# A graph network and expert layer on one core: four stages rewritten (block search, input projection, second projection, last normalisation)

## Chip, cores and metric

The program runs on one core of a Trainium2 chip. The metric is the device time of one execution in microseconds (us). The kernel before takes 2443.0 us, the median of three runs (2442.7 to 2443.2).

## What is computed

Node features `x` are 6250 rows of 256 values; an edge list of 206250 pairs (`src`, `dst`), sorted by `dst`, joins them. The reference does two graph convolutions and then a layer of 16 experts:

```python
def _gcn_conv(z, W, b, row, col, n):
    norm = _gcn_norm(row, col, n)              # 1/sqrt(deg[row]) * 1/sqrt(deg[col])
    h = z @ W
    return segment_sum(h[row] * norm[:, None], col, n) + b

z = batchnorm(relu(_gcn_conv(layernorm(x), W0, b0, row, col, n)), g0, bt0)
z = batchnorm(relu(_gcn_conv(z, W1, b1, row, col, n)), g1, bt1)
x = x + z                                      # self loops are added to the edge list in both
# then: layernorm, gate, the two best of 16 experts, y = xn + weighted sum,
x = x + ((y - mean(y)) / sqrt(var(y) + EPS) * gamma + beta)
```

## The kernel before

Nodes are handled in 49 tiles of 128 (`NT`); each tile is 64 units of 2 nodes, and each unit owns a block of up to 128 edge slots, the last two of them self loops. The kernel turns the edge list into a dense matrix of edge counts, 49 by 49 tiles, and multiplies it with `h`. Its stages run one after the other, each inside its own `nc.Block`, which all engines leave before the next begins. Inside a block each engine runs its own list of instructions in order and waits on semaphores. These stages matter here:

**Edge stage** (`edge_stage`, lines 94 to 329). `dst` and `src` are loaded as 123 rows of 1664 numbers and a last part row. DVE packs both into one code per edge, `dst << 13 | src` (line 234), and SP stores the codes in DRAM (line 150). Then the place where each block begins is searched in two levels. First, the heads of all 1664 rows of 128 edges are spread over all partitions by a product with ones (lines 230 and 313) and compared with the number of each of 7 x 128 windows of 8 nodes (line 239). POOL gathers one row of 128 codes for each window (line 202, seven gathers of 128 rows); DVE counts in it (line 245), POOL gathers 384 codes from there (line 206, seven gathers), and DVE counts those below the first node of each of the four blocks (line 255). Then POOL gathers the codes of the blocks (line 211, 28 gathers). For each of the seven groups of windows, DVE splits the codes into the source's low seven bits and a key (source's high bits times two plus the node in the block), eight instructions count the edges of each node (line 286), and TensorE transposes keys and low bits (lines 320 and 326), which ACT and DVE copy to `m.loT` and `m.keyT` with the block index moved innermost (lines 174 and 263). At the end the number of counted edges is compared with the number expected; two flags, `GOOD` and `BAD`, say which of two ways the convolutions go. `BAD` takes a general way, edge by edge (`any_degrees`, `any_sums`).

**Parameter and degree stages** (`parameter_stage`, `dis_stage`). SP loads six small vectors. The degrees, stored in DRAM by the edge stage, are read back tile by tile, ACT takes the root, DVE the reciprocal, TensorE transposes, and DVE copies the result to `m.dis`. `any_degrees` follows, whose body is skipped when `GOOD` is set.

**Input stage** (`input_stage`). For each of 49 tiles: load `x` (SP), statistics, root on ACT, reciprocal and normalisation on DVE, two transposes on TensorE, a copy by ACT to `lhs`, a product with `W0`, scaling by `m.dis` on ACT into `hf`, and on DVE a rounded high part and the rest, both kept in `m.h` (`project_hi`, `project_lo`). The engines' lists are written out so that a step handles tile t in its first operations and tiles t - 1 to t - 4 in the later ones. The load of tile 48, which has 106 rows, waits for a memset on DVE (line 532).

**Build stage** (`build_stage`) makes one-hot matrices from `m.keyT` and `m.loT`, the counts from them, and the first convolution. **Project stage** (`project_stage`) is the second product: for each tile a load of `z`, half of the normalisation on ACT (line 1088) and half on DVE (line 1111), the product, and again the scaling on ACT and both parts on DVE. It has two buffers for `lhs`, two for the product and two for `hf`. **Product stage**: the second convolution.

**Combine stage** (`combine_stage`, lines 1864 to 1968) handles 25 pairs of tiles: SP loads two parts `y` of a pair, DVE adds them (line 1925), takes statistics (1940, 1951), ACT takes the root (1960), DVE makes the reciprocal (1935) and the shift, minus mean times reciprocal (1944), ACT normalises two tiles into PSUM (1966), DVE multiplies by `gamma` (1930), POOL adds `x + beta` (1911) and SP stores. The order on ACT is written by hand:

```python
for b in range(NB + 1):
    root(b)        # L1960, waits for the statistics of pair b
    norm(b - 1)    # L1966, waits for the shift of pair b - 1
```

and on DVE, for pair b: sum(b), scaled(b - 2), reciprocal(b - 1), statistics(b), shift(b - 1), aggregate(b).

## Time and profile before

The profiled execution took 2444.16 us; the span from its first to its last instruction is 2442.4 us, so 1.8 us lie around it.

| part of the span | us | what it is |
|---|---|---|
| 0 to 126.7 | 126.7 | edge stage |
| 126.7 to 137.7 | 11.0 | parameters, degrees, the skipped `any_degrees` |
| 137.7 to 226.6 | 88.9 | input stage |
| 226.6 to 1003.2 | 776.6 | build stage and first batch normalisation |
| 1003.2 to 1072.4 | 69.2 | project stage |
| 1072.4 to 2342.4 | 1270.0 | product, gate, routing, experts |
| 2342.4 to 2442.4 | 100.0 | combine stage |

Over the span TensorE is busy 83%, DVE 52%, ACT 45%, POOL 17%; TensorE's granted clock is 0.941 of full speed on average. How to read it: the stages do not overlap, so each has its own limit, and a share over the whole span says nothing on one stage. In the rows further below a line names the time in us at which an instruction starts, its duration, the engine (PE is TensorE, PEld its weight loads), the line of the kernel, output and inputs with shapes, and in brackets how long the engine had been idle and what ended that. A row of a group of instructions gives count, busy time in us and the mean in ns.

### The profile page before, as it was taken

The page shows a single profiled execution, that of the slowest core. Times are in us where ns is not written, and L with a number is a line of the kernel's source. Part 1 is how long each engine was busy: PE and PEld are TensorE (multiplying, and loading weights), DVE is VectorE, ACT ScalarE, POOL GpSimd, SP SyncE. Part 2 cuts the span into 40 slices and gives each one's busy share as a digit, 9 for nine tenths or more (in the row PEclk, how much of TensorE's full clock was granted, in tenths as well). Part 3 has the DMA queues.
Part 4 walks back from the last instruction along what each step waited for, and adds up shares of the span by engine and source line. Part 5 has one row for each costly group of instructions (what it writes and reads, how often), then busy time and mean ns, then how long its engine had stood idle before and what let it go on. Part 6 is the DMA issues. An engine that isn't in the chain of part 4 may idle for free. (4 is left out here: it accounts for less than half of the span.)

```text
span 2442.4 us, 39547 instructions
## 1 busy us (share of the span) xinstructions
PE 2027.5 (83%) x11367; PEld 1544.9 (63%) x11367; DVE 1278.4 (52%) x3230; ACT 1101.0 (45%) x1810; POOL 423.9 (17%) x368
## 2 busy tenths in 40 slices
PE   0267999999999999779999999984527999999920
PEld 0145777777777777458888888863425666666610
DVE  3978677777777777452222222223564444444457
ACT  0245777777777777442322322213512333333323
POOL 1500000000000000000000000002322666666623
PEclk9998999999999999899999999995958999999965
DMA  1223211111111111232222222218683444444455
GB/s 48 53 68 122 95 62 61 61 56 56 58 61 61 61 61 61 92 106 88 76 83 86 76 91 77 79 38 276 181 210 98 66 66 66 65 65 65 65 152 180
DMA packets 136958, 213.37 MB, mean 87 GB/s; under 512 B 20885, under 2 KB 113476, under 8 KB 136732
## 3 DMA queue, kind: packets, MB, share of 16 engines
q1 hardware_dynamic: 107292, 160.31, 20.1%
q0 software_dynamic: 25168, 40.61, 9.5%
q10 hardware_dynamic: 4400, 11.31, 1.2%
q8 instruction: 42, 0.69, 0.1%
q14 instruction: 56, 0.46, 0.1%
HBM read 124.35 MB, written 94.25 MB: 90 GB/s over the span
## 5 line engine op out<-in xcount | busy, mean ns | idle before, releaser
L748 PE MATMUL sum_ps_b<-h,counts 128*128 128x512 f32 x2401 | 652.8, 408 | 0.0
L1235 PE MATMUL sum_ps_p<-h,wide 128*128 128x512 f32 x2401 | 558.7, 392 | 9.1 <-DVE wide L1169 9.1
L1235 PEld LDWEIGHTS sum_ps_p<-h,wide 128*128 128x128 f32 x2401 | 448.5, 188 | 101.1 <-DVE wide L1169 9.5
L748 PEld LDWEIGHTS sum_ps_b<-h,counts 128*128 128x128 f32 x2401 | 423.3, 189 | 71.5
L771 ACT ACTIVATE counts<-group_ps 128x784 fp32r<-128x784 f32 x392 | 323.8, 826 | 202.0 <-PE group_ps L739 201.9
L701 DVE TENSOR_TENSOR lo_onehot<-iota,loT 128x1024 bf16<-128x1024 f16 x392 | 269.0, 686 | 0.0
L1329 POOL MEMSET gate_w_sb<- 128x256 f32 x1 | 0.3, 311 | 1423.3 <-POOLq L349 1423.3
L739 PEld LDWEIGHTS group_ps<-key_onehot,lo_onehot 128*128 128x128 bf16 x3136 | 177.6, 116 | 101.1 <-issue 83.9
L739 PE MATMUL group_ps<-key_onehot,lo_onehot 128*128 128x98 bf16 x3136 | 228.3, 215 | 5.5 <-DVE lo_onehot L701 5.5
L695 DVE TENSOR_TENSOR key_onehot<-iota,keyT 128x784 bf16<-128x784 f16 x392 | 219.3, 559 | 2.7 <-PE group_ps L739 1.6
L1810 PEld LDWEIGHTS ye_ps<-ew,hidT 128*128 128x128 f32 x912 | 168.7, 190 | 78.7 <-issue 61.0
L1798 PE MATMUL hid_ps<-ew,xeT 128*128 x456 | 218.2, 601 | 0.1
L1810 PE MATMUL ye_ps<-ew,hidT 128*128 x912 | 215.7, 379 | 1.4 <-DVE hidT L1853 1.4
L779 ACT ACTIVATE count_bytes<-counts 128x768 uint8<-128x768 f32 (+1 forms) x245 | 209.9, 858 | 0.0
L1769 POOL DMA_INDIRECT moe_sums<-ye,slot_target x114 | 180.3, 1582 | 132.8 <-DVE ye L1846 132.8
L605 DVE SCALAR_TENSOR_TENSOR z_p<-sum_ps_p,dis,low_p 128x256 f32<-128x256 f32 x49 | 23.7, 484 | 342.2 <-ACT low_p L599 342.2
L1846 DVE SCALAR_TENSOR_TENSOR ye<-ye_ps,token_weight,ye 128x256 f32<-128x256 f32 x114 | 55.1, 484 | 239.4 <-PE ye_ps L1810 239.4
L599 ACT ACTIVATE low_p<-sum_ps_p,dis 128x256 f32<-128x256 f32 x49 | 23.3, 475 | 340.5 <-PE sum_ps_p L1235 340.5
L1853 DVE TENSOR_SCALAR hidT<-hidT_ps,b_columns 128x128 f32<-128x128 f32 x456 | 128.3, 344 | 40.5 <-PE hidT_ps L1788 40.4
L1759 POOL DMA_INDIRECT xe<-token_rows,slot_source x114 | 112.7, 989 | 119.7 <-POOLq L349 58.7
L415 PE MATMUL h_ps<-w_sb,lhs 128*128 128x256 f32 x392 | 109.9, 409 | 20.9 <-ACT lhs L1088 13.7
L1835 ACT ACTIVATE hid<-hid_ps 128x512 f32<-128x512 f32 x114 | 68.1, 597 | 113.7 <-PE hid_ps L1798 113.7
(258 smaller groups left out, 2082.4 us busy)
## 6 DMA issues: line engine op xcount, KB each, us to landing
counts<-count_bytes SPq DMA_DIRECT2D x49, 784.0 KB, 3.3
bytes_in<-counts SPq DMA_DIRECT2D x49, 784.0 KB, 4.4
y_parts<-moe_sums SPq DMA_DIRECT2D x48, 256.0 KB, 3.2
ew<-in_L_ffn_w ACTq DMA_DIRECT2D x2, 4096.0 KB, 29.2
ew<-in_L_ffn_w SPq DMA_DIRECT2D x4, 2048.0 KB, 16.6
moe_sums<-zero_row POOLq DMA_DIRECT2D x1, 6784.0 KB, 26.3
z_t<-zt_b SPq DMA_DIRECT2D x49, 128.0 KB, 1.7
zt_in<-z_t SPq DMA_DIRECT2D x49, 128.0 KB, 2.1
```

The lines of the kernel that those rows point to most:

```text
L695: dve.tensor_tensor(out[:], m.iota2[:, 0:KEYS, :].unsqueeze(1).to_broadcast([P, 4, KEYS, 2]), column.rearrange("p (g c) -> p g c", g=4).un ...
L701: dve.tensor_tensor(out[:], m.iota4[:].unsqueeze(1).to_broadcast([P, 2, P, 4]), column.rearrange("p (g c) -> p g c", g=2).unsqueeze(2).to_ ...
L739: last = pe.matmul(group_ps[q % RING][:, 4 * g + c, 0:KEYS], lo1[q % AHEAD][:, g, :, c], key1[q % AHEAD][:, 2 * g + c // 2, :, c % 2], sta ...
L748: last = pe.matmul(s.sum_ps[1 - r][:], counts[1 - r][:, h, :], m.h[:, h, :, :].rearrange("p a d -> p (a d)"), start=(h == 0), stop=(h == N ...
L771: act.activation(counts[r][:, :, q * 16:(q + 1) * 16].rearrange("p h (v d) -> p h v d", d=BD), group_ps[q % RING][:, :, 0:KEYS].rearrange( ...
L779: act.activation(bytes_[1 - r][:, first:end, :], counts[1 - r][:, first:end, :].bitcast(F32), ACT.Copy).then_inc(s_byte, 1)
L1235: last = pe.matmul(s.sum_ps[r][:], counts[r][:, h, :], m.h[:, h, :, :].rearrange("p a d -> p (a d)"), start=(h == 0), stop=(h == NT - 1))
L1759: pool.indirect_dma_start(out=xe[t % XE][:], out_offset=None, in_=m.rows, in_offset=bass.IndirectOffsetOnAxis(ap=m.source[:, t:t + 1], axi ...
L1769: pool.indirect_dma_start(out=m.acc, out_offset=bass.IndirectOffsetOnAxis(ap=m.target[:, a:a + 1], axis=0), in_=ye[a % YE][:], in_offset=N ...
L1798: last = pe.matmul(hps[a % 2][:], xT[a % 2][:, k, :], m.ew1[:, k, bass.ds(e, 1), :].rearrange("p o f -> p (o f)"), start=(k == 0), stop=(k ...
L1810: last = pe.matmul(yps[a % 2][:, 0:D], hT[:, k, :], m.ew2[k][:, bass.ds(e, 1), :].rearrange("p o f -> p (o f)"), start=(k == 0), stop=(k = ...
L1853: last = dve.tensor_scalar(hT[:, c, :], tps[a % 2][:, c * P:(c + 1) * P], m.b1t[:, bass.ds(e * 4 + c, 1)], 0.0, ALU.add, ALU.max)
```

## The change

**Edge stage.** The load of each vector is cut into pieces of 96, 16 and 11 rows and the part row; the first piece doesn't wait for the memset of the pad rows. The spreading of the heads and the comparison on all partitions are replaced: DVE compares each of the 13 heads of a partition with all 896 window numbers (`above`), and TensorE adds over partitions in 91 products with a single column. There is one search level: POOL gathers 512 codes for each window at once, and DVE counts in them for all four blocks, comparing whole codes. Search, unpacking and the copies of the seven groups are interleaved on DVE. The key is one subtraction; the transposes write the block index innermost, so that the copies are contiguous. Degrees: two instructions on DVE mark the edges of either node in `m.keyT` (`mine`), and 49 products with one column add them up in PSUM, from where ACT takes the root and DVE the reciprocal into `m.dis`. `parameter_stage` and `dis_stage` are gone; SP loads the six vectors in the edge stage. **Build stage**: the key table has other values and the size it needs.

**Input stage.** Works on 25 pairs of tiles; the normalisation goes to POOL; ACT writes the scaled, rounded high part from PSUM straight into `m.h`, DVE the rest from PSUM in one instruction. The loops are unrolled. The memset for the last tile comes at the beginning of DVE's step 24. **Project stage**: the same two functions for the parts, four buffers for `lhs` and the product, six for the loads, unrolled. **Combine stage**: ACT normalises pair b - 1 first and then takes the root of pair b; mean and variance (`mv`) lie in PSUM.

```diff
-def edge_stage(nc, m, src, dst):
+def edge_stage(nc, m, src, dst, columns):
+    ROW = 4 * P
+    SHIFT = CODE - 7
...
+        pieces = ((0, 96), (96, 112), (112, full))
+        def load(engine, to, vector, s_pads_set, s_in):
+            for first, end in pieces:
+                if first == 96:
+                    engine.wait_ge(s_pads_set, 1)
+                engine.dma_start(to[first:end, :], vector[first * CH:end * CH].rearrange("(p c) -> p c", c=CH)).then_inc(s_in, 16)
+            engine.dma_start(to[full:full + 1, 0:E - full * CH], vector[full * CH:E].rearrange("(a c) -> a c", a=1)).then_inc(s_in, 16)
...
                 for w in range(WT):
-                    pool.indirect_dma_start(out=row_i[:, w, :], out_offset=None, in_=rows,
-                                            in_offset=bass.IndirectOffsetOnAxis(ap=rowi[:, w:w + 1], axis=0)).then_inc(s_rows, 16)
-                pool.wait_ge(s_win, 1)
-                for w in range(WT):
-                    pool.indirect_dma_start(out=win_i[:, w, :], out_offset=None, in_=edges,
-                                            in_offset=bass.IndirectOffsetOnAxis(ap=win_start_i[:, w:w + 1], axis=0)).then_inc(s_window[w], 16)
+                    pool.indirect_dma_start(out=row_i[:, w, :], out_offset=None, in_=edges,
+                                            in_offset=bass.IndirectOffsetOnAxis(ap=row_start_i[:, w:w + 1], axis=0)).then_inc(s_window[w], 16)
...
-                dve.tensor_tensor(head_diag[:], ident16[:].unsqueeze(1).to_broadcast([P, ROWS, P]),
-                                  head[:].unsqueeze(2).to_broadcast([P, ROWS, P]), ALU.mult).then_inc(s_diag, 1)
...
+                for c in range(ROWS):
+                    dve.tensor_scalar(above[:, c, :], bound[:], head[:, c:c + 1], None, ALU.is_gt).then_inc(s_above, 1)
+                dve.wait_ge(s_head_rows, 1)
+                step(dve.tensor_scalar(rowf[:], row_ps[:, 0:WT], -1.0, 0.0, ALU.add, ALU.max))
+                step(dve.tensor_scalar(row_start[:], rowf[:], float(P), None, ALU.mult))
+                dve.tensor_copy(row_start_i[:], row_start[:]).then_inc(s_row, 1)
+                def find(w):
+                    dve.wait_ge(s_window[w], 16)
+                    for j in range(BW):
+                        step.later(dve.tensor_scalar(below[:, j, :], row_i[:, w, :], least[:, w, j:j + 1], 0.0, ALU.is_lt, ALU.add,
+                                                     accum_out=sub[:, w, j:j + 1]))
...
+                def unpack(w):
...
+                    dve.tensor_scalar(lo_i[:, q, :, :], code[:, w, :, :], P - 1, None, ALU.bitwise_and).then_inc(s_lo_i, 1)
+                    step(dve.tensor_scalar(high[:, q, :, :], code[:, w, :, :], 7, None, ALU.arith_shift_right))
...
+                    dve.tensor_tensor(key[:, q, :, :], high[:, q, :, :], base[:, w, :].unsqueeze(2).to_broadcast([P, BW, SLOTS]),
+                                      ALU.subtract).then_inc(s_key, 1)
...
+                def copy_keys(w):
...
+                    dve.tensor_scalar(block_columns(m.keyT, w), pt[q][:], 500.0, -500.0, ALU.min, ALU.max).then_inc(s_ev, 1)
...
+                    step(dve.tensor_scalar(mine[:, q, :, 0], block_columns(m.keyT, w), float(1 << SHIFT), None, ALU.is_lt))
+                    dve.scalar_tensor_tensor(out=mine[:, q, :, 1], in0=block_columns(m.keyT, w), scalar=float(2 << SHIFT), in1=mine[:, q, :, 0],
+                                             op0=ALU.is_lt, op1=ALU.subtract).then_inc(s_mine, 1)
...
+                for w in range(3):
+                    find(w)
+                for w in range(WT):
+                    unpack(w)
+                    if w + 3 < WT:
+                        find(w + 3)
+                    if w >= 1:
+                        copy_keys(w - 1)
+                copy_keys(WT - 1)
...
+                for w in range(WT):
+                    for c in range(ROWS):
+                        last = pe.matmul(row_ps[:, w:w + 1], above[:, c, w * P:(w + 1) * P], one16[:], start=(c == 0), stop=(c == ROWS - 1))
...
+                def degrees(w):
...
+                    for t in range(8 * w, min(8 * w + 8, NT)):
+                        at = (t % 8) * UNITS
+                        last = pe.matmul(deg_ps[:, t:t + 1], mine[:, w % 2, at:at + UNITS, :].rearrange("p b d -> p (b d)"), one16[:], start=True, stop=True)
...
+def project_hi(act, t, hp, m, s):
+    act.activation(m.h[:, t, 0, :], hp, ACT.Copy, scale=m.dis[:, t:t + 1]).then_inc(s.hi, 1)
+def project_lo(dve, t, hp, m, s):
+    dve.scalar_tensor_tensor(out=m.h[:, t, 1, :], in0=hp, scalar=m.dis[:, t:t + 1], in1=m.h[:, t, 0, :].bitcast(F32),
+                             op0=ALU.mult, op1=ALU.subtract).then_inc(s.split, 1)
...
 # input_stage, DVE; for pair b: reciprocal(b - 1), statistics(b), lo(b - 5), aggregate(b)
+                    if b == NB - 1:
+                        dve.wait_ge(s_tr, NB - RING)
+                        dve.memset(xs[b % RING][96:P, 0, :], 0.0).then_inc(s_zero, 1)
...
+                    if b >= 5:
+                        a = b - 5
+                        dve.wait_ge(s.hi, min(2 * a + 2, NT))
+                        for t in range(tiles_of(a)):
+                            project_lo(dve, 2 * a + t, hp[a % 3][:, t, :], m, s)
...
+            def _(pool):
+                for b in range(NB):
+                    pool.wait_ge(s_rstd, b + 1)
+                    for t in range(tiles_of(b)):
+                        last = pool.tensor_scalar(xs[b % RING][:, t, :], xs[b % RING][:, t, :], mv[b % 3][:, t, 0:1], rstd[b % 3][:, t:t + 1],
+                                                  ALU.subtract, ALU.mult)
...
 # input_stage, ACT
+                for b in range(NB + 4):
+                    if b < NB:
+                        act.wait_ge(s_mv, b + 1)
+                        wait(act, s_rstd, b - 1)
+                        act.activation(root[b % 2][:], mv[b % 3][:, :, 1], ACT.Sqrt, bias=m.eps[:, 0:1]).then_inc(s_root, 1)
+                    if 2 <= b < NB + 2:
...
+                        act.activation(lhs[a % LHS][:, 0:n].rearrange("p t k n -> p (t k n)"), pt[a % 2][:, 0:n * D], ACT.Copy).then_inc(s_lhs, 1)
+                    if b >= 4:
...
+                        for t in range(tiles_of(a)):
+                            project_hi(act, 2 * a + t, hp[a % 3][:, t, :], m, s)
...
 # project_stage: ACT lhs half(t), hi(t - 2); DVE lhs half(t), lo(t - 2)
-    RING = 4
+    RING, LHS, OUT = 6, 4, 4
...
 # combine_stage
-        st, mv = sb("ln2_stats", [P, 2, 6], 2), sb("ln2_mv", [P, 2, 2], 3)
+        st, mv = sb("ln2_stats", [P, 2, 6], 2), [ctx.enter_context(nc.psum_tensor(f"ln2_mv{i}", [P, 2, 2], F32)) for i in range(3)]
...
                 for b in range(NB + 1):
-                    if b < NB:
-                        act.wait_ge(s_mv, b + 1)
-                        wait(act, s_rstd, b - 1)
-                        act.activation(root[b % 2][:], mv[b % 3][:, :, 1], ACT.Sqrt, bias=m.eps[:, 0:1]).then_inc(s_root, 1)
                     if b >= 1:
...
                         last.then_inc(s_norm, 1)
+                    if b < NB:
+                        act.wait_ge(s_mv, b + 1)
+                        wait(act, s_rstd, b - 1)
+                        act.activation(root[b % 2][:], mv[b % 3][:, :, 1], ACT.Sqrt, bias=m.eps[:, 0:1]).then_inc(s_root, 1)
```

## Rows read from the trace of the kernel before

**Rows 1.** Busy time by stage: PE, PEld, DVE, ACT, POOL, then clock, DMA share, GB/s.

```profile
0.00:126.70 126.70, 17.73 (x62) 10.93 (x62) 83.21 (x277) 20.07 (x23) 45.30 (x61) 1.00 0.20 49
...
137.70:226.60 88.90, 67.93 (x294) 45.29 (x294) 74.51 (x296) 50.67 (x147) 0.48 (x2) 0.98 0.25 75
...
1003.20:1072.40 69.20, 55.80 (x196) 34.99 (x196) 44.65 (x147) 42.54 (x98) 0.00 (x0) 0.94 0.33 97
...
2342.40:2442.40 100.00, 0.00 (x0) 0.00 (x0) 69.71 (x201) 31.96 (x75) 31.01 (x25) 0.50 0.62 194
```

**Rows 2.** The same view of two stretches of the edge stage.

```profile
2.70:26.20 23.50, 0.00 (x0) 0.00 (x0) 1.11 (x7) 1.28 (x1) 1.82 (x13) 1.00 0.17 70
...
83.30:126.70 43.40, 16.19 (x58) 10.50 (x58) 42.32 (x169) 17.23 (x21) 18.78 (x19) 1.00 0.21 29
```

**Rows 3.** Timeline of the edge stage up to the first load of the input stage.

```profile
26.21 0.17 DVE L228 TENSOR_SCALAR head_i<-dst_i 128x13 int32<-128x13 int32 x1 [20.44 <-DMA dst_i<-in_dst]
...
28.44 1.89 DVE L234 SCALAR_TENSOR_TENSOR dst_i<-dst_i,src_i 128x1664 int32<-128x1664 int32 x1
...
47.05 1.17 POOL L202 DMA_INDIRECT row_i<-edge_codes,rowi  x1 [42.36 <-DVE rowi L241]
...
65.76 0.41 DVE L253 TENSOR_SCALAR win_i<-win_i 128x384 int32<-128x384 int32 x1 [3.48 <-DMA win_i<-edge_codes,win_start_i]
...
135.41 0.21 DVE L399 COPY dis<-dis_ps 128x49 f32<-128x49 f32 x1 [0.43 <-PE dis_ps L404]
137.73 1.55 SPq L497 DMA_DIRECT2D x_rows<-in_x  x3
```

**Rows 4.** Groups of instructions between 28 and 83 us: count, busy us, mean ns.

```profile
L255 DVE TENSOR_SCALAR_CACHE_REDUCE below<-win_i,first 128x384 bf16<-128x384 int32 x21 | 11.8, 609 | 0.2
...
L243 DVE TENSOR_SCALAR row_i<-row_i 128x896 int32<-128x896 int32 x1 | 0.6, 627 | 12.4 <-DMA row_i<-edge_codes,rowi 12.4
...
L313 PEld LDWEIGHTS head_ps<-head_diag,ones 128*128 128x128 f16 x4 | 0.4, 126 | 29.2 <-issue 29.2
```

**Rows 5.** DMA issues up to 60 us: count, KB, us from issue to landing.

```profile
edge_codes<-dst_i SPq DMA_DIRECT2D x1, 832.0 KB, 3.4
```

**Rows 6.** Groups of instructions between 83 and 124 us.

```profile
L211 POOL DMA_INDIRECT code<-edge_codes,start_i x19 | 19.5, 1024 | 5.8 <-issue 5.8
```

**Rows 7.** Line 515: minimum, median, maximum ns, first and last start.

```profile
L515 DVE BATCH_NORM_STATS2 ln_stats<-x_rows x49: 405/425/428, 139.9 to 218.5; 128x6 f32<-128x256 f32 x49
```

**Rows 8.** Groups of instructions in the middle of the input stage.

```profile
L415 PE MATMUL h_ps<-w_sb,lhs 128*128 128x256 f32 x172 | 44.7, 382 | 0.0
...
L422 ACT ACTIVATE hf<-h_ps,dis 128x256 f32<-128x256 f32 x44 | 20.9, 474 | 23.3 <-PE h_ps L415 23.3
...
L565 ACT ACTIVATE ln_root<-ln_mv,eps 128x1 f32<-128x1 f32 x43 | 12.5, 290 | 1.2 <-DVE ln_mv L527 0.3
```

**Rows 9.** Line 1835: minimum, median, maximum ns, first and last start.

```profile
L1835 ACT ACTIVATE hid<-hid_ps x114: 597/597/598, 1864.3 to 2331.1; 128x512 f32<-128x512 f32 x114
```

**Rows 10.** Costliest groups of the page: busy us, mean ns, idle before.

```profile
L1846 DVE SCALAR_TENSOR_TENSOR ye<-ye_ps,token_weight,ye 128x256 f32<-128x256 f32 x114 | 55.1, 484 | 239.4 <-PE ye_ps L1810 239.4
```

**Rows 11.** Groups of instructions in the middle of the project stage.

```profile
L1088 ACT ACTIVATE lhs<-zt_in,bn_offset,bn_scale 128x128 f32<-128x128 f32 x45 | 21.8, 484 | 0.0
```

**Rows 12.** Timeline of the combine stage: its first shift, and one pair.

```profile
2351.65 0.14 DVE L1944 SCALAR_TENSOR_TENSOR ln_shift<-ln_mv,ln_rstd 128x2 f32<-128x2 f32 x1
...
2385.75 1.26 POOL L1911 TENSOR_TENSOR res<-y_scaled,x_plus_beta 128x512 f32<-128x512 f32 x1 [2.25 <-DVE y_scaled L1930]
2386.31 0.72 DVE L1944 SCALAR_TENSOR_TENSOR ln_shift<-ln_mv,ln_rstd 128x2 f32<-128x2 f32 x1
...
2387.11 0.65 DVE L1925 TENSOR_TENSOR y_sum<-y_parts 128x512 f32<-128x512 f32 x1
...
2387.43 1.04 ACT L1966 ACTIVATE y_norm<-y_sum,ln_shift,ln_rstd 128x256 f32<-128x256 f32 x2
...
2389.27 1.26 POOL L1911 TENSOR_TENSOR res<-y_scaled,x_plus_beta 128x512 f32<-128x512 f32 x1 [2.25 <-DVE y_scaled L1930]
```

More of the change, by code:

```diff
@@ L49 @@
 BW = WIN // BD
-WSLOTS = 3 * P
 WT = 7
@@ L158, in _ @@
[L158 to L171 removed]
+                load(act, src_i, src, s_pads_src, s_src_in)
@@ L494, in load @@
                     else:
-                        at = tile_at(sp, x_bytes, t, D, F32)
-                        wait(sp, s_tr, t - RING + 1)
-                        sp.dma_start(xs[r][:], at).then_inc(s_x[r], 16)
-                for t in range(3):
-                    load(t, t)
-                sp.dma_start(w[:], w0.rearrange("(k p) n -> p k n", p=P)).then_inc(s_w, 16)
-                steps(sp, lambda t, r, u: load(t + 3, (r + 3) % RING) if has(t, -3) else None)
+                        sp.dma_start(xs[r][:], row_tiles(x, b)).then_inc(s_x[r], 16)
```

491 lines of the change are left out of this document (182 added, 309 removed).

## The prediction

> **What bounds the kernel now.** I read the windows by stage first [rows 1]. The stages follow one another, and the change touches four of them: the edge stage (126.7 us), the input stage (88.9), the project stage (69.2) and the combine stage (100.0). Then I read each stage's own limit.
>
> In the edge stage nobody is the bottleneck for long; it is a chain. The vectors land only at 26.2 [rows 3], over engines that are busy to a share of 0.17 and move 70 GB/s [rows 2]: three of sixteen. POOL starts the first gather at 47.05, DVE gets the codes for the second search level at 65.76 [rows 3], and from 83.3 on DVE is busy 42.3 of 43.4 us [rows 2]. The input stage's first load is issued at 137.73, 2.1 us after the last instruction of the degree stage [rows 3].
>
> In the input stage DVE is busy 74.5 of 88.9 us [rows 1]; tiles start every (218.5 - 139.9) / 48 = 1.64 us [rows 7]. The project stage shows no full engine (PE 55.8 of 69.2 us, [rows 1]): with two buffers the four steps of a tile wait for each other, 56.0 / 45 = 1.24 us per tile in the middle (45 starts in the 56 us of rows 11). In the combine stage the pair repeats every 2389.27 - 2385.75 = 3.52 us. The shift of 128x2 numbers takes 0.14 us when POOL is idle, but 0.72 when POOL's addition runs, and ends with it (2387.03 against 2387.01); only then can ACT normalise [rows 12].
>
> **Edge stage, step by step.** *Loads.* 96 and 16 rows spread over all engines, 11 over eleven. The nearest row is the store of 832 KB from 128 rows, which landed 3.4 us after issue [rows 5]. Two vectors of that size share the engines: 3.4 to 6.8 us, after the pad memset that released the old loads at about 2.7, where the stretch of [rows 2] begins, so 6.1 to 9.5; I take 8.5. By the Trainium skill (DMA: Bandwidth & Descriptors, on why a DMA increments its semaphore by 16), a DMA uses the largest number of engines up to 16 that divides its row count, so 3 for 123 and 16 for 96. The share of 0.17 agrees; no row shows a count of 96 or 11.
>
> *First gather.* After the load: heads 0.4, packing 1.9 [rows 3], then 13 comparisons of 128x896 two-byte numbers. The row of that shape in four bytes has 0.627 [rows 4]. Half of it is 0.31; counting instructions run at 0.609 for 384, in proportion 1.42 for 896 [rows 4]. I take 0.40, nearest to a plain comparison of narrow numbers: 5.2 (4.1 to 18.5). Then 91 products with one column, which only load weights: 0.126 each for the loads of rows 4; half of that if they overlap. I take 0.08: 7.3 (5.7 to 11.5). The store of the codes (3.4) lies beside this. Three small DVE instructions and POOL's start: 1.5. Sum 8.5 + 0.4 + 1.9 + 5.2 + 7.3 + 1.5 = 24.8 against 47.05: 22 us gained (28 to 3).
>
> *Gathers.* POOL must now issue 7 + 28 gathers without the pause of a second level. One costs 1.024 plus 5.8 / 19 of idle time = 1.33 [rows 6], so 35 cost 46.5, until 71.3. DVE's first search can begin 3.5 us after the first gather (the wait at 65.76, [rows 3]), at 28.3; a search is four counts over 512, each 0.609 x 512 / 384 = 0.81 at most, with additions 3.8. Three take until 40, and POOL needs the fourth's result after 19 gathers, at 50: DVE keeps ahead, and POOL sets the pace. The last codes land at 74.8.
>
> *Tail.* DVE spent 43.4 / 7 = 6.2 us per group before [rows 2]; counting degrees (eight instructions) is replaced by two marks, and copies write contiguously. After the last codes there remain one unpacking, two copies, eight products, a root, a sum and the flags: between one such group and two, 5 to 12.4; I take 7.5, 82.3. *Change of stage*: the parameter and degree stages vanish, the 2.1 us of the skipped stage stay. First load at 84.4: **53.3 us gained** (62 to 35).
>
> **Input stage.** DVE loses the normalisation and the rounding, but a new circle closes. In step b ACT takes the root of pair b, copies `lhs` of b - 2 and writes two high parts of b - 4; only then can DVE, in step b + 1, make two low parts of b - 4, and its aggregate comes behind them, for which ACT's next root waits. Per pair: root 0.29, high parts 2 x 0.474 [rows 8], copy of 512 from PSUM 0.597 [rows 9], low parts 2 x 0.484 (nearest: line 1846, from PSUM and SBUF, [rows 10]), aggregates about 0.25: 3.05. Neighbours on an engine overlap: two normalisations of 0.55 take 1.04 in rows 12, 0.06 per join; four joins and the shorter pitch of PSUM copies make about 0.4. I take 2.66 (2.2, PE's own 4 x 2 x 0.26 = 2.1 of rows 8 with little else, to 3.05). Before, a pair took 3.27. 24 x 0.61 = 14.7. POOL's two normalisations are hidden if under 2.6; its addition of two inputs of 512 takes 1.26 [rows 12], so they are. The last load now comes when its data are needed at once, about 3 us (a landing, [rows 5]), of which the old order lost some 1.5 too. **13 us gained** (22 to 0).
>
> **Project stage.** Four buffers let engines run ahead. Per tile ACT has 0.484 [rows 11] and 0.474, less an overlap 0.8 to 0.96; PE four records of 0.26 = 1.04 at most, since ends overlap [rows 8]. I take 0.93: 45 x (1.24 - 0.93) = **14 us gained** (19 to 8). The first tiles run at the low clock as before (mean 0.94, [rows 1]).
>
> **Combine stage.** Two edits. Statistics in PSUM: the shift reads one SBUF operand instead of two, so I expect its 0.14 back beside POOL. Order: ACT normalises at once. From POOL's start: shift begins at 0.56, ends 0.70; normalisation 0.75 to 1.79; 0.80 from its end to POOL's next start (2388.47 to 2389.27): 2.59. But the sum of two SBUF operands, which so far began when POOL had ended [rows 12], would now begin beside it; if it is held until 1.26 it ends at 1.95, and the pair takes 2.75. I take 2.75: 24 x 0.77 = **18.5 us gained** (22 to 9). The Trainium skill (SBUF — State Buffer, two separate sides) says that a DVE instruction with two SBUF inputs and a POOL instruction that reads SBUF exclude each other, whichever starts first, for the whole instruction. The shift's rows agree. By that rule the sum is held, as taken; without it the stage would gain 22. Loads and stores have to run 3.52 / 2.75 times as fast: a share of 0.62 [rows 1] becomes about 0.8, still below 1.
>
> **Sum.** 53.3 + 13 + 14 + 18.5 = 98.8. The profiled execution took 2444.2, its span 2442.4; 2444.2 - 98.8 = 2345.4, and the median of the runs lies 1.2 lower: 2344.
>
> **Rivals.** *A: the shift stays held.* If an instruction with one operand in PSUM also waits for POOL, the normalisation starts at 1.31 and the pair takes 3.15; 24 x 0.40 = 9.6 dearer: 2354. For it: no row shows PSUM and SBUF beside POOL's addition. Against: the statistics, one operand, run beside it unhindered. 15%.
> *B: the search moved to PE is dear.* Comparisons at 0.9 and loads at 0.126: 13 x 0.5 + 91 x 0.046 = 10.7, and a tail of 11 instead of 7.5: 2358. For it: all 13 comparisons must be through before PE's first product. 17%.
> *C: the input stage's circle at 3.05 and a stall at its end.* 24 x 0.39 + 3 = 12: 2356. For it: every step crosses ACT and DVE twice. 15%.
> *D: the new count fails and `BAD` is set.* Marks, slots or the count expected (now 206250 + 6272) wrong by one edge, and both convolutions go edge by edge: 1664 steps with at least one gather of 1.33 each, twice, 4400 us, less the 2000 us or so of build and product: about 4700. It decides at the end of the edge stage. Against: the search gathers 512 codes where 264 edges are usual for eight nodes, so nothing should be cut. 2%.
>
> **How the numbers follow.** Forecast 50%, A 15%, B 17%, C 15%, D 2%, no change 1%. Below the forecast the best ends of all parts give 2319, which needs all at once; two of A to C together give about 2370. Range 2322 to 2371. A measurement of this kernel tells changes of 0.2% (5 us) from none; faster 0.97, same 0.01, slower 0.02.
>
> **What would show it.** Edge: `dst` waited for until 8 to 9 us, first gather near 25, gathers without pauses until about 71, first load of the input stage near 84. Input: pairs every 2.7 us, with ACT's root waiting for DVE's aggregate; PE waiting. Project: tiles every 0.93 us with PE or ACT nearly full. Combine: shift at 0.14 beside POOL, pairs every 2.75 us with the sum held. It is wrong if comparisons take over 1 us, if the input pair stays above 3, or if loads of the combine stage land late.

## The result and the profile after

The changed kernel took 2336.9 us (median of 4 runs, 2336.8 to 2339.0), the kernel before on the same chip 2443.1 us: a ratio of 0.957, with a 95% interval of 0.9555 to 0.9579. The forecast was 2344 us, the range 2322 to 2371. The profiled execution took 2336.8 us over a span of 2334.8, 107.6 less than the span before.

The windows by stage of the changed kernel, with the columns of [rows 1]; a stage runs here from its own first load (the build stage from its first one-hot) to the next one's:

```profile
0.00:80.67 80.67, 19.38 (x198) 15.84 (x198) 55.80 (x147) 10.70 (x17) 39.77 (x55) 1.00 0.34 77
80.67:159.42 78.75, 61.06 (x294) 48.01 (x294) 46.84 (x176) 37.73 (x99) 59.90 (x51) 0.98 0.29 86
159.42:938.77 779.35, 762.76 (x5635) 588.70 (x5635) 542.51 (x1084) 552.64 (x785) 2.42 (x1) 0.99 0.17 68
938.77:988.93 50.16, 44.42 (x196) 38.20 (x196) 36.43 (x98) 42.01 (x98) 0.00 (x0) 0.92 0.47 134
988.93:2257.05 1268.12, 1121.17 (x5179) 862.90 (x5179) 462.04 (x1223) 401.28 (x680) 346.19 (x280) 0.94 0.39 96
2257.05:2334.80 77.75, 0.00 (x0) 0.00 (x0) 61.72 (x201) 31.85 (x75) 31.08 (x25) 0.50 0.80 250
```

| stage | before, us | after, us | gain | forecast |
|---|---|---|---|---|
| edge, parameters, change of stage | 137.7 | 80.7 | 57.1 | 53.3 |
| input | 88.9 | 78.8 | 10.1 | 13 |
| build | 776.6 | 779.4 | -2.8 | 0 |
| project | 69.2 | 50.2 | 19.0 | 14 |
| product to experts | 1270.0 | 1268.1 | 1.9 | 0 |
| combine | 100.0 | 77.8 | 22.2 | 18.5 |

**Edge stage.** The timeline of the changed kernel, for the rows that answer to [rows 3]:

```profile
11.87 0.17 DVE L219 TENSOR_SCALAR head_i<-dst_i 128x13 int32<-128x13 int32 x1 [4.12 <-DMA dst_i<-in_dst]
...
12.29 1.89 DVE L222 SCALAR_TENSOR_TENSOR dst_i<-dst_i,src_i 128x1664 int32<-128x1664 int32 x1
14.10 4.80 DVE L225 TENSOR_SCALAR above<-bound,head 128x896 f16<-128x896 f16 x13
...
18.95 2.59 PE L286 MATMUL row_ps<-one,above 128*128 128x1 f16 x91 [18.95 <-DVE above L225]
...
23.06 1.16 POOL L197 DMA_INDIRECT row_i<-edge_codes,row_start_i  x1 [16.64 <-DVE row_start_i L230]
...
70.91 0.43 DVE L245 TENSOR_SCALAR lo_i<-code 128x512 int32<-128x512 int32 x1 [1.45 <-DMA code<-edge_codes,start_i]
...
78.19 0.15 DVE L279 TENSOR_SCALAR flags<-bad 128x1 int32<-128x1 f32 x1
80.67 0.99 SPq L417 DMA_DIRECT2D x_rows<-in_x  x2
```

The destinations are used at 11.87, 14.3 us earlier than before but later than forecast; the 91 products take 2.59 us together; the first gather starts at 23.06 instead of 47.05. From the last codes (70.91) to the last flag (78.19) the tail takes 7.4 us. POOL's gathers of codes between 23 and 79 us, count, busy us, mean ns, idle before:

```profile
L202 POOL DMA_INDIRECT code<-edge_codes,start_i x28 | 27.4, 978 | 8.5 <-issue 8.5
```

It never waits for a search ("issue" is idle time in which the profile shows nothing that the engine waits for): 0.98 + 8.5 / 28 = 1.28 us per gather, from the first to the last.

**Input stage.** One pair in the timeline, and then the end of the stage:

```profile
120.22 0.29 ACT L493 ACTIVATE ln_root<-ln_mv,eps 128x2 f32<-128x2 f32 x1 [1.10 <-DVE ln_mv L463]
...
120.54 0.17 DVE L446 RECIPROCAL ln_rstd<-ln_root 128x2 f32<-128x2 f32 x1 [0.36 <-ACT ln_root L493]
...
120.81 2.43 POOL L430 TENSOR_SCALAR x_rows<-x_rows,ln_mv,ln_rstd 128x256 f32<-128x256 f32 x2 [0.18 <-DVE ln_rstd L446]
120.89 0.83 ACT L366 ACTIVATE h<-h_ps,dis 128x256 fp32r<-128x256 f32 x2
...
121.76 0.88 DVE L370 SCALAR_TENSOR_TENSOR h<-h_ps,dis,h 128x256 fp32r<-128x256 f32 x2 [0.38 <-ACT h L366]
122.55 0.24 DVE L463 BATCH_NORM_AGGREGATE ln_mv<-ln_stats 128x2 f32<-128x6 f32 x2
122.82 0.29 ACT L493 ACTIVATE ln_root<-ln_mv,eps 128x2 f32<-128x2 f32 x1 [1.10 <-DVE ln_mv L463]
...
143.69 0.29 ACT L493 ACTIVATE ln_root<-ln_mv,eps 128x2 f32<-128x2 f32 x1 [1.10 <-DVE ln_mv L463]
...
144.12 0.30 SPq L415 DMA_DIRECT2D x_rows<-in_x  x1
...
148.41 0.43 DVE L451 BATCH_NORM_STATS2 ln_stats<-x_rows 128x6 f32<-128x256 f32 x1 [4.17 <-DMA x_rows<-in_x]
...
149.73 0.30 ACT L493 ACTIVATE ln_root<-ln_mv,eps 128x2 f32<-128x2 f32 x1 [4.53 <-DVE ln_mv L463]
```

Root to root is 2.60 us (2.61 on average): root, copy, two high parts on ACT, two low parts (which waited 0.38 for them) and the aggregates on DVE. Beside it POOL normalises for 2.43 of these 2.61 us. The last load is issued at 144.12 and its statistics start at 148.41: the last root comes at 149.73, not at 143.69 + 2.61 = 146.30.

**Project stage.** Groups between 950 and 980 us:

```profile
L1041 PE MATMUL h_ps<-w_sb,lhs 128*128 128x256 f32 x141 | 30.6, 379 | 0.0
...
L1027 ACT ACTIVATE lhs<-zt_in,bn_offset,bn_scale 128x128 f32<-128x128 f32 x35 | 16.9, 482 | 0.1
L366 ACT ACTIVATE h<-h_ps,dis 128x256 fp32r<-128x256 f32 x35 | 16.6, 474 | 0.3
```

PE has no idle time, ACT 0.4 us; a tile takes 0.87 us.

**Combine stage.** One pair, to be laid beside [rows 12]:

```profile
2270.67 1.27 POOL L1830 TENSOR_TENSOR res<-y_scaled,x_plus_beta 128x512 f32<-128x512 f32 x1 [1.32 <-DVE y_scaled L1849]
2271.23 0.14 DVE L1863 SCALAR_TENSOR_TENSOR ln_shift<-ln_mv,ln_rstd 128x2 f32<-128x2 f32 x1
...
2271.41 1.06 ACT L1881 ACTIVATE y_norm<-y_sum,ln_shift,ln_rstd 128x256 f32<-128x256 f32 x2 [1.35 <-DVE ln_shift L1863]
2271.51 0.97 DVE L1844 TENSOR_TENSOR y_sum<-y_parts 128x512 f32<-128x512 f32 x1
...
2272.50 0.69 DVE L1849 TENSOR_TENSOR y_scaled<-y_norm,gamma_sb 128x512 f32<-128x512 f32 x1
...
2273.27 1.26 POOL L1830 TENSOR_TENSOR res<-y_scaled,x_plus_beta 128x512 f32<-128x512 f32 x1 [1.33 <-DVE y_scaled L1849]
```

From POOL to POOL 2.60 us. The shift takes 0.14 beside POOL's addition; the sum is held (0.97 instead of the 0.65 to 0.69 that it takes when POOL is idle), but it ends at 2272.48, within 0.01 of the normalisation, for which the scaling waits anyway. In six of the 25 pairs the sum also waits for its loads, 2.5 us in all; three pairs are longer for it, 0.8 us together.

### The profile page after: what moved, and what is told of

Same layout as the page of the kernel before. It is cut to its first block and busy times, and to the rows that moved or that the text cites. A ratio compares the mean times of both kernels' runs of the same rounds, so it can differ in the third digit from the quotient of the medians.

```text
span 2334.8 us, 38181 instructions
## 1 busy us (share of the span) xinstructions
PE 2008.8 (86%) x11502; PEld 1553.6 (67%) x11502; DVE 1205.3 (52%) x2929; ACT 1076.2 (46%) x1754; POOL 479.4 (21%) x411
## 5 line engine op out<-in xcount | busy, mean ns | idle before, releaser
L1729 PEld LDWEIGHTS ye_ps<-ew,hidT 128*128 128x128 f32 x912 | 168.6, 190 | 78.5 <-issue 60.8
L630 DVE TENSOR_TENSOR key_onehot<-key_table,keyT 128x784 bf16<-128x784 f16 x392 | 218.0, 556 | 3.3 <-PE group_ps L674 2.3
L1741 ACT ACTIVATE xeT<-xe_ps 128x256 f32<-128x256 f32 x114 | 43.8, 384 | 166.6 <-PE xe_ps L1700 166.6
```

The source lines that it names most:

```text
L630: dve.tensor_tensor(out[:], m.iota2[:].unsqueeze(1).to_broadcast([P, 4, KEYS, 2]), column.rearrange("p (g c) -> p g c", g=4).unsqueeze(2). ...
L1729: last = pe.matmul(yps[a % 2][:, 0:D], hT[:, k, :], m.ew2[k][:, bass.ds(e, 1), :].rearrange("p o f -> p (o f)"), start=(k == 0), stop=(k = ...
```

## The experiments

Each was timed beside the kernel before on the same chip, and each stage read in the windows of its own profile. "Changed kernel" is the one above, with its 2337 us. A stage that a run left as it was still varied from profile to profile: input 78.5 to 81.1 us, project 50.0 to 51.4, combine 76.8 to 79.5, product to experts 1263 to 1268. A difference of one or two us in a single stage window therefore says little; the time of one pair or tile says more.

**1. Statistics in SBUF again (c_stats_sbuf).**

```diff
-        ..., [ctx.enter_context(nc.psum_tensor(f"ln2_mv{i}", [P, 2, 2], F32)) for i in range(3)]
+        ..., sb("ln2_mv", [P, 2, 2], 3)
```

> The changed kernel with one thing undone: the combine stage's mean and variance lie in SBUF again; ACT's new order stays. Theory (a DVE instruction with two SBUF operands is held by POOL's addition): the shift, 0.14 us beside POOL in the changed kernel, is held again and ends with POOL's addition, 1.27 us after its start instead of 0.70; the normalisation starts about 0.57 us later, so the pair takes about 3.15 us instead of 2.59 and the run 2337 + 24 x 0.57 = about 2350 us. Rival (the order of ACT's root alone brought the gain): shift 0.7 us long, but the pair stays within 0.1 us of 2.59, about 2337 us.

2352.5 us, the combine stage 92.7 us (+14.9). Its timeline:

```profile
2311.92 1.26 POOL L1830 TENSOR_TENSOR res<-y_scaled,x_plus_beta 128x512 f32<-128x512 f32 x1 [1.91 <-DVE y_scaled L1849]
2312.48 0.72 DVE L1863 SCALAR_TENSOR_TENSOR ln_shift<-ln_mv,ln_rstd 128x2 f32<-128x2 f32 x1
...
2313.24 1.05 ACT L1881 ACTIVATE y_norm<-y_sum,ln_shift,ln_rstd 128x256 f32<-128x256 f32 x2 [1.90 <-DVE ln_shift L1863]
...
2315.10 1.26 POOL L1830 TENSOR_TENSOR res<-y_scaled,x_plus_beta 128x512 f32<-128x512 f32 x1 [1.91 <-DVE y_scaled L1849]
```

The shift is held (0.72) and ends with POOL's addition, the pair takes 3.18 us. The theory holds: where one operand of 128x2 numbers lies is worth 0.58 us per pair.

**2. The old order of ACT (c_old_order).** ACT takes the root of the next pair ahead of the normalisation.

```diff
+                    root(b)
                     normalise(b - 1)
-                    root(b)
```

> The changed kernel with one thing undone: in the combine stage ACT takes the next pair's root before it normalises this pair, as in the kernel before; mean and variance stay in PSUM. Theory (both edits carry a part): the shift stays at 0.14 us, but the normalisation must wait for the next pair's aggregate and root: root can start about 0.95 us after POOL's start, normalisation at about 1.2 instead of 0.74, so the pair takes about 3.0 us and the run 2337 + 24 x 0.41 = about 2347 us. Rival (statistics in PSUM did all): pair 2.6, about 2337 us.

2344.4 us, the stage 87.3 us (+9.5). POOL starts at 2310.14 and 2313.12, so the pair takes 2.98 us; between them ACT takes the next pair's root before it normalises:

```profile
2311.11 0.26 ACT L1879 ACTIVATE ln_root<-ln_mv,eps 128x2 f32<-128x2 f32 x1 [1.77 <-DVE ln_mv L1870]
```

The theory holds (it said about 3.0). Undone singly the two edits cost 14.9 and 9.5, undone together (the kernel before) 22.2: each carries its part, and they nearly add.

**3. One load of 123 rows (e_one_load).**

```diff
-        pieces = ((0, 96), (96, 112), (112, full))
+        pieces = ((0, full),)
```

> The changed kernel with the old loads of the two edge vectors: one piece of 123 rows each, after the pads are set. Theory (the edge stage is a chain that starts with this load): the destinations land at about 26 us instead of 11.9, everything behind moves by about 14 us, the run takes about 2351 us. Rival (the constants or POOL would have been late anyway, or the spread load costs others what it gains): less than 10 us are lost.

The whole load waits for the memset of the pad rows again, as in the kernel before, so two things are undone at once. 2351.5 us (+14.5); the destinations are used at 25.76 instead of 11.87, and the input stage's first load comes at 94.2 instead of 80.7. The theory holds: of 13.9 us, 13.5 arrive at the end of the stage. This is the only part of the edge stage's 57.1 us that was undone by itself. What the search, the gathers and the degrees gave is read from the timeline.

**4. Two buffers in the project stage (p_two_buffers).**

```diff
-    RING, LHS, OUT = 6, 4, 4
+    RING, LHS, OUT = 6, 2, 2
```

> The changed kernel with two instead of four left-operand and two instead of four product buffers in the project stage; the high parts are still written by ACT. Theory of the prediction (four buffers let the engines run ahead): a tile takes 1.1 to 1.2 us instead of 0.87, the run about 2337 + 45 x 0.28 = 2350 us. Rival (the shorter chain per tile did it, without the separate rounding): a tile stays at 0.87 to 0.93 us, 2337 to 2340 us.

2358.8 us, the stage 74.2 us: more than the theory asked for, and 5 us more than before the change. Two tiles in the timeline:

```profile
962.69 0.49 ACT L1027 ACTIVATE lhs<-zt_in,bn_offset,bn_scale 128x128 f32<-128x128 f32 x1 [0.94 <-PE h_ps L1041]
...
963.58 0.48 DVE L370 SCALAR_TENSOR_TENSOR h<-h_ps,dis,h 128x256 fp32r<-128x256 f32 x1 [0.53 <-ACT h L366]
...
964.17 0.73 PEld L1041 LDWEIGHTS h_ps<-w_sb,lhs 128*128 128x128 f32 x4 [1.06 <-ACT lhs L1027]
...
965.41 0.49 ACT L1027 ACTIVATE lhs<-zt_in,bn_offset,bn_scale 128x128 f32<-128x128 f32 x1 [0.94 <-PE h_ps L1041]
```

2.72 us for two tiles: the operand waits for the product before, the high part stands behind the operand on ACT, the low part behind the high part, and the next product needs the low part, since it now frees the PSUM buffer. (The low part ends at 964.06 and the product's weight load starts at 964.17. The bracket names ACT's operand that ended at 964.10, but in ACT's order that is the operand of the tile after.) In the old chain the scaling to float32 freed it. With two buffers the new chain is the slower one.

**5. The old chain with four buffers (p_old_chain).**

```diff
-                        project_hi(act, t - 2, ...)                  # high part straight into h
+                        act.activation(hf[...], hp[...], ACT.Copy, scale=...)
...
+                        dve.tensor_copy(m.h[:, t - 2, 0, :], hf[...])  # ahead of DVE's half of lhs(t)
-                        project_lo(dve, t - 2, ...)
+                        dve.tensor_tensor(m.h[:, t - 2, 1, :], hf[...], m.h[:, t - 2, 0, :].bitcast(F32), ALU.subtract)
```

> The changed kernel with the project stage's old chain per tile and the new number of buffers: ACT scales the product into a float32 tile, DVE rounds the high part and subtracts; four operand, four product and four scaled tiles. Theory (the buffers are the whole gain, and the high part by ACT only shifts work): ACT, with 0.87 us per tile, stays the pace, or DVE with its three instructions of about 0.21 + 0.26 + 0.40 = 0.87 to 0.95 us; the stage takes 50 to 54 us (changed kernel 50.2, kernel before 69.1), the run 2337 to 2341 us. Rival (the high part by ACT carries at least half of the 19 us): stage above 59 us, run above 2346 us.

Six loads, unrolled lists and ACT's scaling two tiles behind the operand stay as in the changed kernel. 2350.7 us, the stage 64.1 us: the theory fell, and the time is the rival's; the next run tells whether its reason is. DVE in the timeline:

```profile
961.92 0.29 DVE L1052 CAST h<-hf 128x256 fp32r<-128x256 f32 x1 [0.47 <-ACT hf L1034]
962.12 0.34 DVE L1056 TENSOR_SCALAR lhs<-zt_in,bn_scale,bn_offset 128x128 f32<-128x128 f32 x1
```

DVE is idle 0.47 us in front of the rounding, and its half of the operand stands behind that.

**6. The half ahead of the rounding; in the combine stage the shift ahead of the statistics (p_half_first_c_shift_first).**

```diff
-    rounding(t - 2); half(t); subtraction(t - 2)
+    half(t); rounding(t - 2); subtraction(t - 2)
...
-    reciprocal(a); statistics(b); shift(a); aggregate(b)
+    reciprocal(a); shift(a); statistics(b); aggregate(b)
```

> Two orders are changed, each to be read in the windows of its own stage; the project stage is that of the run with the old chain and four buffers. Project: DVE makes its half of tile t's operand ahead of the rounding of tile t - 2, not behind it. Theory (with the rounding ahead, product t waits for DVE's half, that for the rounding of t - 2, that for the scaling and the product of t - 2: 1.1 + 0.05 + 0.47 + 0.10 + 0.20 + 0.34 + 0.07 = 2.3 us for two tiles, whatever the buffers; so the order, not the engine that rounds, sets 1.14 us per tile): the tile falls to 0.87 to 0.95 us, the stage from 64 to 51 to 55 us. Rival (DVE's three instructions per tile are what is too much): the stage stays above 60 us. Combine: reciprocal and shift ahead of the statistics. Theory (DVE is full, 2.58 of 2.59 us, with the sum held by POOL): the pair stays at 2.55 to 2.6 us and the stage at 77 to 79 us. Rival (the chain scaling, reciprocal, statistics, shift, normalisation is what binds): the normalisation starts about 0.5 us earlier and the pair falls towards 2.1 to 2.3 us, the stage to 70 us or less.

2335.5 us. The project stage falls from 64.1 to 53.6 us (0.92 per tile): with four buffers the order on DVE was the old chain's limit. Of the 19.0 us, 69.2 to 64.1 is the buffers with the old chain (and the unrolled lists and two more loads), 64.1 to 53.6 the order, 53.6 to 50.2 the high part by ACT itself, taken in this sequence. The combine stage takes 75.1 us (changed kernel 77.8), between the two theories; its pair takes 2.49 us where no load is late, against 2.60. What it met:

```profile
2270.00:2320.00 50.00, 0.00 (x0) 0.00 (x0) 47.93 (x160) 24.68 (x60) 25.29 (x20) 0.50 0.96 301
```

```profile
2292.33 0.69 DVE L1850 TENSOR_TENSOR y_sum<-y_parts 128x512 f32<-128x512 f32 x1 [0.39 <-DMA y_parts<-moe_sums]
```

DVE is busy 47.9 of 50 us, at a DMA share of 0.96. The sum waits for its loads here as it does in the changed kernel, but less: 0.6 us in two pairs against 2.5 in six. The order is worth about 24 x 0.11 = 2.6 us; how much of it is seen depends on the loads (run 11).

**7. POOL scales ACT's half of the operand (p_pool_half).** In the project stage `pool.tensor_scalar(...)` takes the place of `act.activation(lhs[...][:, 0, :], ...)`.

> The changed kernel with one instruction moved in the project stage: POOL instead of ACT scales the first half of each tile's left operand (128x128). Theory (ACT is the only full engine, 0.87 us per tile for its two instructions): ACT needs 0.47, POOL an estimated 0.6 (half of the 1.22 us that it took for 128x256 in the input stage), DVE about 0.75; the tile falls to 0.75 to 0.80 us, the stage from 50 to about 46 us, the run to about 2332 us. Rival (PE, whose records also stand without a gap, sets the pace): the tile stays at 0.86 to 0.87 us and the run at 2337 us. Second rival (POOL and DVE hinder each other on SBUF): the tile takes longer than 0.87 us.

2338.1 us, the stage 50.9 us, the tile still 0.86. Groups between 950 and 980 us:

```profile
L1043 PE MATMUL h_ps<-w_sb,lhs 128*128 128x256 f32 x141 | 30.6, 379 | 0.0
...
L366 ACT ACTIVATE h<-h_ps,dis 128x256 fp32r<-128x256 f32 x35 | 16.6, 474 | 13.6 <-PE h_ps L1043 13.6
L1026 POOL TENSOR_SCALAR lhs<-zt_in,bn_scale,bn_offset 128x128 f32<-128x128 f32 x34 | 15.5, 456 | 15.1 <-DMA zt_in<-z_t 14.9
```

ACT now waits 13.6 us for PE, DVE is idle 4.5 us, POOL waits for loads, and the tile is no shorter: the first rival. PE is the bound of the stage, and ACT had been level with it. (That PE's records leave no gap would not show it: they leave none in run 6 either, at 0.92 us per tile.)

**8. The input stage's normalisation on DVE (i_norm_dve).** The two `pool.tensor_scalar` of a pair become `dve.tensor_scalar`, behind the reciprocal.

> The changed kernel with the input stage's normalisation back on DVE (two instructions of about 0.40 us per pair, behind the reciprocal); POOL does nothing there. Theory (the pair of 2.61 us is a circle of ACT and DVE in which DVE's instructions stand one behind the other): two times 0.33 to 0.40 us are added to the circle, the pair takes 3.2 to 3.4 us and the run 2337 + 24 x 0.7 = about 2354 us. Rival (POOL, busy 2.43 of 2.61 us, sets the pace and DVE has 0.57 us to spare): the pair takes 2.6 to 2.85 us, at most 2343 us.

2341.0 us, the stage 84.2 us (+5.4), root to root 123.29 - 120.40 = 2.89 us. The theory fell: the added 0.73 us stand in good part where DVE had waited for the high parts, and only 0.28 lengthen the pair, DVE being busy 26.0 of 30 us. The rival's bound of 2.85 was nearer. Its reason is not borne out: POOL does nothing here and the pair is longer, so POOL was not the pace of the changed kernel.

**9. A buffer of its own for the last tile (i_last_tile).**

```diff
-                    if b == NB - 1:
-                        dve.wait_ge(s_tr, NB - RING)
-                        dve.memset(xs[b % RING][96:P, 0, :], 0.0).then_inc(s_zero, 1)
...
+                dve.memset(xs[RING][96:P, 0, :], 0.0).then_inc(s_zero, 1)   # a fifth buffer, at the start
...
-                for b in range(2, NB):
+                for b in (2, 3, NB - 1, *range(4, NB - 1)):
```

> The changed kernel with a buffer of its own for the last tile of the input stage, zeroed and loaded at the start instead of behind the last full pair. Theory (the end of the stage waits for this load: DVE idle 4.17 us, ACT's last root 3.4 us later than a pair's rhythm of 2.61 would put it): the stage becomes 3 to 4 us shorter, the run about 2333 to 2334 us. Rival (the tail of products behind it takes that time anyway): less than 1 us, 2336 to 2337 us.

2330.7 us; the input stage 74.7 instead of 78.8 us. The theory holds for the stage. The run gains 6.2; the rest lies in stages that were not touched.

**10. Destinations first; aggregates ahead of the low parts (e_dst_first_i_aggr_first).**

```diff
 def _(act):
+                act.wait_ge(s_dst_in, 16 * (len(pieces) + 1))
                 load(act, src_i, src, s_pads_src, s_src_in)
...
-    pack; 13 comparisons
+    13 comparisons; pack
...
-    low_parts(b - 5); aggregate(b)
+    aggregate(b); low_parts(b - 5)
```

> The kernel with the last tile's own buffer (2330.7 us), with two orders changed, each to be read in its own stage. Edge: ACT issues the load of the sources only when the destinations have landed, and DVE compares the heads before it packs. Theory (the destinations landed at 11.9 us because both vectors shared the engines at about 240 GB/s): they land at 6 to 7.5 us, the comparisons start at about 7, the first gather at 17 to 19 us instead of 23.1, and the first load of the input stage at 74 to 77 instead of 80.7. Rival (a fixed cost of the small pieces set 11.9): landing stays above 10 us. Second rival (DVE or the landing of the sources takes the gain back): the first gather stays above 21 us. Input: aggregates ahead of the low parts. Theory (the circle of ACT and DVE sets 2.61 us, POOL with 2.43 us is next): the pair falls to 2.43 to 2.48 us, the stage gets 3 to 4 us shorter. Rival (PE's four transposes and eight products set it): the pair stays at 2.55 to 2.61 us. In all about 2322 us by the theories.

2322.3 us.

```profile
6.78 1.53 ACTq L145 DMA_DIRECT2D src_i<-in_src  x3
...
14.71 0.36 SPq L153 DMA_DIRECT2D edge_codes<-dst_i  x1
...
20.78 1.16 POOL L198 DMA_INDIRECT row_i<-edge_codes,row_start_i  x1 [14.37 <-DMA edge_codes<-dst_i]
```

The sources' load is issued at 6.78, when the destinations have landed: alone they land by 6.8 us, beside the sources at 11.9, as the theory has it. But the first gather starts at 20.78 only, between the theory's 19 and the second rival's 21. POOL waits for the codes' store, issued at 14.71: packing now ends later, and the store took 5.8 us where the changed kernel's took 3.5. The stage gains 2.5 us of the 5 by which the destinations land earlier. In the input stage a pair takes POOL 2.41 us, and the stage 69.7 instead of 74.7:

```profile
90.00:135.00 45.00, 44.78 (x232) 36.09 (x231) 35.32 (x133) 30.14 (x76) 45.00 (x38) 1.00 0.37 110
```

POOL is full, as the theory has it; PE's records are nearly so, and run 12 tells the two apart.

**11. Everything found (all_found).** Runs 9 and 10, the shift first, and `sp.wait_ge(s_codes, 16)` ahead of the small loads.

> Everything that the runs found, in one kernel: the last run's two orders and the last tile's buffer, reciprocal and shift ahead of the statistics in the combine stage, and one thing new: the six small parameter loads are issued only when the store of the codes has landed, not right behind it. Edge, theory (the small loads share the queue with the store, which landed 5.8 us after issue instead of 3.5, and POOL's first gather at 20.8 waited for it alone): the store lands after about 3.5 us, the first gather starts at 18 to 18.6 us, the first load of the input stage at 75.5 to 76.5 instead of 78.2. Rival (the store is slow for another reason): the first gather stays at 20 to 21 us. Combine: the stage takes 74 to 76 us, as with the shift first alone, against 77.8 in the changed kernel. In all 2317 us by the theory, 2320 by the rival.

2322.0 us, ratio 0.951 (0.9496 to 0.9522). The store still took 4.8 us and the first gather started at 19.99: the rival. The traces show what makes the store longer: here one engine of sixteen (DMA share 0.06) still moves rows of it from 18.0 to 19.0 us, in run 10 until 19.7, while in the changed kernel its bytes are through by 17.3. Why one engine falls behind stays open. The combine stage took 77.0 us, not 75: its pair is 2.49 as in run 6, but late loads stretch single pairs by 2.6 us in all. It is the best version, with run 10, 0.6% below the changed kernel.

**12. What POOL pays for by form (i_pool_forms).** In run 11's kernel:

```diff
-    tensor_scalar(x, x, mean, inv, ALU.subtract, ALU.mult)
+    t == 0:       tensor_scalar(x, x, inv, mean, ALU.mult, ALU.add)
+    t == 1, odd:  tensor_scalar of each half of 128, mean, inv, ALU.subtract, ALU.mult
```

> One look at what POOL's normalisation costs by its form, in the kernel with everything found. The first tile of each pair is scaled and shifted (multiply, then add) with the wrong numbers, so it is not normalised; the second tile is normalised as before (subtract, then multiply), in even pairs in one instruction of 256 elements, in odd pairs in two of 128. Known: 1.22 us for 256 elements, subtract and multiply, in place; 0.46 for 128, multiply and add, into another buffer. Theory (the subtraction is dear): multiply and add takes about 0.85 us for 256, subtract and multiply 0.62 for 128. Rival (it is the length: past some point the price per element rises, or working in place is dear): multiply and add takes 1.2 us for 256, and 128 elements about 0.46 to 0.6 in either form. If the pair of 2.41 us is POOL's, it shortens by what POOL saves, down to about 2.3.

One execution, 2318.0 us; this kernel leaves out the normalisation of each pair's first tile. POOL's groups from 77 to 150 us:

```profile
L443 POOL TENSOR_SCALAR x_rows<-x_rows,ln_mv,ln_rstd 128x128 f32<-128x128 f32 x24 | 18.8, 791 | 0.0
L440 POOL TENSOR_SCALAR x_rows<-x_rows,ln_mv,ln_rstd 128x256 f32<-128x256 f32 x12 | 14.6, 1219 | 0.0
L438 POOL TENSOR_SCALAR x_rows<-x_rows,ln_rstd,ln_mv 128x256 f32<-128x256 f32 x24 | 13.3, 554 | 24.0 <-DVE ln_rstd L456 23.5
```

The operations make the price: 0.55 against 1.22 us for the same 256 elements. The theory holds, and more strongly than expected; whether it is the subtraction or the order of the two operations was not told apart. The input stage takes 66.0 us against 70.1 in run 11, about 2.2 per pair: POOL, now busy 33.9 of 40 us from 90 to 130, had been its pace there. What sets the 2.2 was not tried.

## Why the prediction was right, and where its terms were off

The parts add up to 108.5 us against 98.8; the stages that were not touched lose 0.9. The 8.6 us by which the profiled time lies below the sum are a balance: edge, project and combine gave 3.8, 5.0 and 3.7 more than forecast, input 2.9 less.

**Loads: too early by 3.4 us, outside the bound.** "8.5" measured 11.87 (6.1 to 9.5 was allowed). Twice 3.4 us behind 2.7, the upper end, is 9.5. Two windows of the changed kernel:

```profile
8.00:10.00 2.00, 0.00 (x0) 0.00 (x0) 0.00 (x0) 0.00 (x0) 0.00 (x0) 1.00 0.65 93
10.00:12.00 2.00, 0.00 (x0) 0.00 (x0) 0.13 (x1) 0.00 (x0) 0.00 (x0) 1.00 0.02 3
```

At 10 us the engines are done but for the last part row of the destinations, 6 KB, which moves at 10.5; at 11.87 DVE starts. So the moving ends 1.0 us beyond the upper end, and another 1.3 us lie between the last bytes and the landing that is seen, for which the estimate had no term of its own. The Trainium skill (DMA: Bandwidth & Descriptors, on the anatomy of one DMA, where the two microseconds go) says of a DMA that GpSimd issues that its semaphore is raised only when the last byte is confirmed as written, and that this makes up most of a fixed cost of about 2 us. These loads are issued by SP and ACT; the windows show the same kind of gap for them, 1.3 us.

**First gather: right for wrong reasons.** 24.8 forecast, 23.06 measured. The comparisons took 4.85 us (5.2 said), the products 2.63 with their start (7.3 said, 5.7 the least allowed): 0.028 us per product against the 0.08 that I took from halving a weight load of 128 columns. The weight loads of these products follow each other at this pitch, though one is recorded with 0.10 us; the row in [rows 4] was the duration of one, not the pitch. The error of the load and that of the products cancelled to 1.7 us, which is luck.

**Gathers and tail: as said.** 1.28 against 1.33 us per gather, no pause, a tail of 7.4 against 7.5. POOL sets this stretch: it never waits for DVE, though DVE is nearly full beside it (19.05 of 20 us from 43 to 63).

**Input: the circle right (2.61 against 2.66), the ends wrong.** The circle is what it was taken for: run 10 opens it and the pair shortens. From the first root to the last the stage gains 13.7 us (78.9 to 65.2), with 3.4 us for the last load where 3 was taken (run 9 gets 4.0 back). Two ends were put at nothing: the first root comes 3.9 us after the first load instead of 3.0, and from the last root to the end of the stage it is 9.7 us against 7.0. So 13.7 - 0.9 - 2.7 = 10.1. That more tiles are on their way behind the last root is the likely reason for the second; it was not tried. And POOL's price was mis-sized by two: I took 1.26 us for both normalisations, from an addition, and they take 2.43. They stayed hidden, by luck, with 0.18 us to spare. Run 10 shortened the circle and POOL became the pace at 2.41.

**Project: 19.0 against 14.** The tile takes 0.87, not 0.93. The step "four buffers let engines run ahead" was right but not whole: the buffers give 5 us with the old chain, the new chain with two buffers loses 5, and only together do they give 19 (runs 4 to 6). What bound the old chain with four buffers was DVE's order (run 6), which I had not read; that order with two buffers was not tried. That PE or ACT would be nearly full was right; it is PE (run 7).

**Combine: 22.2 against 18.5.** Both edits worked as taken (runs 1 and 2); rival A is out, with the shift at 0.14 us. The hold of the sum was seen as forecast, but mis-sized: it ends 0.54 us after POOL, not 0.69 (its time when POOL is idle); the held shift of [rows 12], too, ends 0.02 us after POOL's addition and not 0.14. That puts it level with the normalisation, and the pair at 2.60, next to the 2.59 given for no hold. The rule of the Trainium skill (SBUF — State Buffer, SBUF: two separate sides) agrees with runs 1 and 2: a DVE instruction with one operand in PSUM runs beside POOL, 0.14 us, one with two in SBUF does not, 0.72. One of the prediction's signs of being wrong did appear in small: loads land late in six pairs, at a DMA share of 0.80.

Rival B is out (products at 2.6 us, tail 7.4), C too as to its circle (its stall at the end came, with 3.4 us), D as well.

**Not foreseen.** The build stage takes 2.8 us more, although its instructions are the same: between its last statistics and the normalisation of the batch DVE waits 6.6 us for the change of stage instead of 4.3. The same stage took 776.6 us in run 8, with 4.1 us there, where POOL does nothing in the input stage, and 777.5 to 779.4 in the other runs, with 6.5 or 6.6 us there. The traces differ in one more thing: in the changed kernel and in runs 2, 9 and 12, two packets of 8 KB of a queue that the profile calls "instruction" move in this wait, about 2 us before DVE goes on; in the kernel before and in run 8 none does. Whether DVE waits for them, and what POOL's part in it is, was not tried. The 1.9 us from product to experts lie within what that stage varies.

## What to carry to other kernels

Read the order of the instructions on each engine before you credit buffers: a wait that stands in front of another tile's work makes a circle which no buffer opens, and a buffer freed later needs more of its kind. Where an engine is said to hide a piece of work, price that piece by its own operations, and name how much room is left, for the next improvement will use it up. An operand of two numbers can decide a stage, by the memory that it lies in.

## What the runs showed of the hardware

- POOL takes 1.22 us for 128x256 with subtract and multiply, 0.55 with multiply and add, 0.79 for 128x128 with subtract and multiply, 0.46 with multiply and add: from 128 to 256 elements 3.3 against 0.8 ns each. (The 0.46 went into another buffer, the others stayed in place.)
- 91 products of one column, 128x128 weights each, take 2.59 us.
- A held DVE instruction ends with POOL's (the 128x2 shift) or 0.54 us after it (the 128x512 sum, 0.65 to 0.69 alone).
